# When the shared feed-forward unit of each block runs, and where its rows wait

### Which function is being tuned?

```python
x = x + gat(layernorm(x), adj)                 # sublayer A, per graph
xn = layernorm(x)
shared = gelu(xn @ W1s + b1s) @ W2s + b2s      # every token, 128 -> 512 -> 128
mask   = weights of the top 2 of 8 experts     # softmax(xn @ Wr), top_k
h      = gelu(einsum('bsd,edf->bsef', xn, W1p) + b1p)
routed = einsum(einsum(h, W2p) + b2p, mask)    # 512 wide
x = x + shared + routed                        # layer 0
x = x + gcn(layernorm(x), adj)                 # sublayer C, per graph
x = x + ffn_top2_of_8(layernorm(x))            # layer 1, 256 wide, no shared part
```

### What does the change do?

The shared unit of a block is given out by two rules in place of one. It is placed ahead of the F units of a beat, and counted among the 8 steps, when its number is under 3 plus the number of C blocks gathered so far; it is placed behind them when the count is still under 8. Its rows are stored to DRAM (`rows_d`, one store of 256 KB a block) after the transposing DMA for the logits, and are read from there by a transposing DMA into the ring of four `xs_t` that the F units use. `xt_f` has two buffers in place of three. Places of A's rows are reused only when that store is done too. The stream of steps is drained at the end of a beat that no beat with units follows.

```diff
-STEPS_IN_BEAT = 8
+STEPS_IN_BEAT = {"A": 8, "C": 8, None: 8}
+AHEAD = 3
...
-            steps = 0
-            if shared and part0.get(("A", shared[0]), t) + 4 <= t:
-                units_in[t].append(("S", shared.pop(0)))
+            steps, limit = 0, STEPS_IN_BEAT[SEQ[t][0] if SEQ[t] else None]
+            there = [b for b in shared if part0.get(("A", b), t) + 4 <= t]
+            for b in there:
+                if b < AHEAD + sum(kind == "C" for kind, _ in given):
+                    units_in[t].append(("S", b))
+                    shared.remove(b)
+                    steps += SH
             for l, g in ROUTES:
-                while ffn[l, g] and not scatters[l, g] and scattered_at[l, g] < t and steps < STEPS_IN_BEAT:
+                while ffn[l, g] and not scatters[l, g] and scattered_at[l, g] < t and steps < limit:
                     units_in[t].append(ffn[l, g].pop(0))
                     steps += (K0, K1)[l]
...
+            if shared and shared[0] in there and steps < limit:
+                units_in[t].append(("S", shared.pop(0)))
...
+    busy = [t for t in range(BEATS) if units_in[t]]
+    flush_after = {max(q for q, (n, _) in enumerate(STEP) if BEAT_OF[n] == t) for t in busy if t + 1 not in busy}
+    flush_after |= {LAST[UNIT_NO["F", *r, UNITS[r] - 1]] for r in ROUTES} | {len(STEP) - 1}
...
+        rows_d = [nc.dram_tensor(f"rows{b}", (BLK, 2 * D), F16, kind="Internal").ap() for b in range(NB)]
-        xt_f = [sb(f"xt_f{k}", [P, C, 2, P], F16) for k in range(3)]
+        xt_f = [sb(f"xt_f{k}", [P, C, 2, P], F16) for k in range(2)]
...
                 if name == "tr_f":
                     sp.wait_ge(ln_f.lo, b + 1)
-                    if b >= 3:
-                        sp.wait_ge(small_set, SMALL["logits_0", b - 3] + 1)
-                        sp.wait_ge(up, LAST[UNIT_NO["S", b - 3]] + 1)
-                    transposed(xt_f[b % 3], xhl_of(0, b), tr_f[b % 3])
+                    if b >= 2:
+                        sp.wait_ge(small_set, SMALL["logits_0", b - 2] + 1)
+                    transposed(xt_f[b % 2], xhl_of(0, b), tr_f[b % 2])
+                    need(sp, kept[b % 4], 16 * (b // 4))
+                    sp.dma_start(rows_d[b].rearrange("(c p) d -> p c d", p=P), xhl_of(0, b))\
+                      .then_inc(kept[b % 4], 16)
...
+            def rows_in_place(n):
+                u = units[n]
                 if n >= 4:
+                    sp.wait_ge(up, LAST[n - 4] + 1)
+                if u[0] == "S":
+                    sp.wait_ge(kept[u[1] % 4], 16 * (u[1] // 4 + 1))
+                    src = rows_d[u[1]]
+                else:
+                    _, layer, g, m = u
+                    r = route_no(layer, g)
+                    if m == 0:
+                        sp.wait_ge(scattered[r], 16 * 2 * COLS[layer, g])
+                    src = xs_d[r % XS][m * UNIT:(m + 1) * UNIT, :]
+                sp.dma_start_transpose(xs_t[n % 4][:], src).then_inc(xs_in[n % 4], 16)
...
                 if u[0] == "S":
-                    b = u[1]
-                    xt = xt_f[b % 3]
+                    xs = xs_t[n % 4]
                     if k == 0:
-                        pe.wait_ge(tr_f[b % 3], 16 * (b // 3 + 1))
+                        pe.wait_ge(xs_in[n % 4], 16 * (n // 4 + 1))
```

More of the change, by code:

```diff
@@ L210, in mk_adj_ffn_kernel @@
     STEP = [(n, k) for n, u in enumerate(units) for k in range(steps_of(u))]
-    flush_after = {LAST[UNIT_NO["F", *r, UNITS[r] - 1]] for r in ROUTES} | {len(STEP) - 1}
+    busy = [t for t in range(BEATS) if units_in[t]]
+    flush_after = {max(q for q, (n, _) in enumerate(STEP) if BEAT_OF[n] == t) for t in busy if t + 1 not in busy}
+    flush_after |= {LAST[UNIT_NO["F", *r, UNITS[r] - 1]] for r in ROUTES} | {len(STEP) - 1}
     def stream():
@@ L430, in mk_adj_ffn_kernel @@
         deg_eps, normed = sem("deg_eps"), sem("normed")
-        tr_f, tr_b, tr_g = sems("tr_f", 3), sems("tr_b", 2), sems("tr_g", 2)
+        tr_f, tr_b, tr_g = sems("tr_f", 2), sems("tr_b", 2), sems("tr_g", 2)
         small_set, small_got = sem("small_set"), sem("small_got")
@@ L440, in mk_adj_ffn_kernel @@
         xs_in = sems("xs_in", 4)
+        kept = sems("kept", 4)
         up, gelu, down, y_out, y_add = (sem(n) for n in ("up", "gelu", "down", "y_out", "y_add"))
@@ L484, in rows_gone @@
                 eng.wait_ge(scattered[route_no(*r)], 16 * 2 * COLS[r])
+                if was[0] == "A":
+                    eng.wait_ge(kept[was[1] % 4], 16 * (was[1] // 4 + 1))
         def last_step(layer, g):
@@ L580, in zero_rows, with rows_there @@
                              z.unsqueeze(1).to_broadcast([P, per, 2 * D])).then_inc(xs_zeroed[k], 16)
-            def slots_in(n):
-                _, layer, g, m = [u for u in units if u[0] == "F"][n]
-                r = route_no(layer, g)
+            def rows_in_place(n):
+                u = units[n]
                 if n >= 4:
[L587 to L590, removed]
+                    sp.wait_ge(up, LAST[n - 4] + 1)
[9 more added lines that the diff above has]
+                sp.dma_start_transpose(xs_t[n % 4][:], src).then_inc(xs_in[n % 4], 16)
+            def rows_there(n, t):
+                u = units[n]
+                if u[0] == "S":
+                    return SEQ.index(("A", u[1])) + 2 < t
+                return SCATTERED_BY[u[1:3]] < t
             def transposed(dst, src, done):
@@ L641, in _ @@
                     if k == 0:
-                        while loaded < sum(u[0] == "F" and SCATTERED_BY[u[1:3]] < BEAT_OF[n] for u in units[:n + 3]):
-                            slots_in(loaded)
+                        while loaded < min(n + 3, len(units)) and rows_there(loaded, BEAT_OF[n]):
+                            rows_in_place(loaded)
                             loaded += 1
@@ L1214, in up_product @@
                 if u[0] == "S":
-                    b = u[1]
-                    xt = xt_f[b % 3]
+                    xs = xs_t[n % 4]
                     if k == 0:
-                        pe.wait_ge(tr_f[b % 3], 16 * (b // 3 + 1))
-                        if b == 0:
+                        pe.wait_ge(xs_in[n % 4], 16 * (n // 4 + 1))
+                        if u[1] == 0:
                             pe.wait_ge(w_lo, PIECES)
-                    pe.matmul(h[:], w1s_h[:, k, :], xt[:, :, 0, :], start=True, stop=False)
-                    pe.matmul(h[:], w1s_l[:, k, :], xt[:, :, 0, :], start=False, stop=False)
-                    pe.matmul(h[:], w1s_h[:, k, :], xt[:, :, 1, :], start=False, stop=True).then_inc(up, 1)
+                    pe.matmul(h[:], w1s_h[:, k, :], xs[:, 0, :], start=True, stop=False)
+                    pe.matmul(h[:], w1s_l[:, k, :], xs[:, 0, :], start=False, stop=False)
+                    pe.matmul(h[:], w1s_h[:, k, :], xs[:, 1, :], start=False, stop=True).then_inc(up, 1)
                     return
@@ L1226, in up_product @@
                 r = route_no(layer, g)
-                f = KIND_NO[n]
-                xs = xs_t[f % 4]
+                xs = xs_t[n % 4]
                 if k == 0:
@@ L1231, in up_product @@
                         pe.wait_ge(r_slot, SLOT * r + 14)
-                    pe.wait_ge(xs_in[f % 4], 16 * (f // 4 + 1))
+                    pe.wait_ge(xs_in[n % 4], 16 * (n // 4 + 1))
                     _, experts[n] = nc.values_load_multi_w_load_instructions(
```

### What does the profiler show before the change?

The page is one execution under the profiler, slowest core; times in us unless marked ns, Lnnn a source line. Parts: engine busy times, 40 slices in busy tenths (PEclk is TensorE's granted clock), DMA queues, the critical chain, the costliest instruction groups (busy, mean ns, idle before and its releaser), DMA issues.

```text
span 1015.2 us, 23019 instructions
## 1 busy us (share of the span) xinstructions
PE 778.3 (77%) x7786; PEld 674.0 (66%) x7786; DVE 478.8 (47%) x1814; ACT 416.6 (41%) x704; POOL 594.2 (59%) x617
## 2 busy tenths in 40 slices
PE   6974777999999999799898798879609978108700
PEld 2342565899999998699888787878609867107700
DVE  3283976574454753656556445656463332201111
ACT  1131533555555555456555445547414633003300
POOL 2000265037550377748761877667778777777775
PEclk9695988999999999899999999879859979658955
DMA  3257256444553243446664366369438688337722
GB/s 90 85 144 211 71 145 140 106 113 117 111 99 60 56 106 103 94 95 116 121 132 92 96 124 117 97 111 208 118 78 172 158 175 158 101 76 155 186 72 72
DMA packets 252032, 118.75 MB, mean 117 GB/s; under 512 B 163173, under 2 KB 241034, under 8 KB 251927
## 3 DMA queue, kind: packets, MB, share of 16 engines
q1 hardware_dynamic: 235542, 83.71, 39.2%
q0 software_dynamic: 16384, 33.59, 12.5%
HBM read 32.30 MB, written 51.38 MB: 82 GB/s over the span
## 4 chain that ended last, share of the span: by engine, by line
POOL 36%; issue 11%; PE 8%; DVE 2%; DMA 2%; ACT 1%; POOLq 0%; SPq 0%; ACTq 0%
POOL gy L714 20%; POOL xs L699 14%; PE ps_y L1281 4%; POOL rs_b L689 1%; POOL rs_g L689 1%; PE ps_h L1241 1%; DMA xs_t<-xs 1%; PE ps_h L1243 1%; PE ps_h L1242 1%; DMA gy<-ys,slot_u 1%; DMA ys<-ysb 0%; PE ps_y L1272 0%; PE ps_s L1205 0%; DMA xs<-xhl,slot_u 0%; DVE X L917 0%
## 5 line engine op out<-in xcount | busy, mean ns | idle before, releaser
L714 POOL DMA_INDIRECT gy<-ys,slot_u x256 | 253.1, 989 | 124.5 <-issue 74.1
L699 POOL DMA_INDIRECT xs<-xhl,slot_u x256 | 257.8, 1007 | 76.4 <-issue 75.3
L804 ACT ACTIVATE hid<-ps_h 128x512 f32<-128x512 f32 x304 | 178.2, 596 | 286.5 <-PE ps_h L1243 212.9
L1281 PE MATMUL ps_y<-w2p,hid 128*128 x1280 | 181.7, 288 | 2.1 <-ACT hid L804 2.1
L1281 PEld LDWEIGHTS ps_y<-w2p,hid 128*128 128x128 f32 x1280 | 161.5, 197 | 10.4 <-issue 2.5
L1241 PE MATMUL ps_h<-xs_t,w1p_h 128*128 128x128 f16 x640 | 120.4, 223 | 21.7 <-ACT hid L804 16.4
L1241 PE MATMUL ps_h<-xs_t,w_h 128*128 128x128 f16 x320 | 66.4, 237 | 89.9 <-DMA xs_t<-xs 87.7
L1242 PE MATMUL ps_h<-xs_t,w1p_h 128*128 128x128 f16 x640 | 120.3, 223 | 0.0
L1243 PE MATMUL ps_h<-xs_t,w1p_l 128*128 128x128 f16 x640 | 120.3, 223 | 0.0
L1281 PE MATMUL ps_y<-w,hid 128*128 x640 | 94.4, 295 | 2.4 <-ACT hid L804 2.4
L1241 PEld LDWEIGHTS ps_h<-xs_t,w_h 128*128 x320 | 33.7, 105 | 92.8 <-issue 91.8
(11 more groups left out here) (221 smaller groups left out, 1638.9 us busy)
## 6 DMA issues: line engine op xcount, KB each, us to landing
ys<-ysb SPq DMA_DIRECT2D x80, 256.0 KB
xs<-adj_b SPq DMA_DIRECT2D x9, 1024.0 KB, 6.0
X<-in_x SPq DMA_DIRECT2D x16, 256.0 KB, 3.3
xs<-xhl,slot_u POOLq DMA_INDIRECT x256, 2.2
gy<-ys,slot_u POOLq DMA_INDIRECT x256
result<-X SPq DMA_DIRECT2D x16, 256.0 KB
adj_a<-in_adj SPq DMA_DIRECT2D x16, 128.0 KB, 2.3
adj_b<-in_adj SPq DMA_DIRECT2D x32, 64.0 KB
```

What stands on the lines that cost most here:

```text
L699: pool.indirect_dma_start(xs_d[r % XS], bass.IndirectOffsetOnAxis(ap=slot_u[:, r, k, j:j + 1], axis=0), xhl_of(layer, START[layer, g] + j ...
L714: pool.indirect_dma_start(gy[:, n % 2, k, c, :], None, ys_d[layer, GROUP_OF[layer][b]], bass.IndirectOffsetOnAxis(ap=slot_u[:, r, k, c0 + ...
L804: act.activation(hid[b % 4][:], ps_h[b % 3][:], ACT.Gelu, scale=1.0 / WSCALE).then_inc(gelu, 1)
L1281: ins = pe.matmul(o, hid[q % 4][:, t], w, start=False, stop=last, skip_group_check=True)
```

### How fast was the old version?

| What | Value |
|---|---|
| median of three runs | 1009.8 us |
| the profiled execution's own time | 1017.1 us |
| its span in the profile | 1015.2 us |
| PE, DVE, ACT, POOL busy | 778.3, 478.8, 416.6, 594.2 us |
| mean granted TensorE clock | 0.875 of full |
| chain of waits: POOL, issue, PE | 36%, 11%, 8% of the span |
| POOL scatters (L699), 256 | 257.8 us, 1007 ns each |
| POOL gathers (L714), 256 | 253.1 us, 989 ns each |
| DMA packets, bytes | 252032, 118.75 MB |

### What happened to the run time?

Run time went up by 0.7%.

The change made the kernel 0.7% slower: 1018.8 us against 1011.6 us for the kernel before (medians of 20 runs each), ratio 1.007 with a 95% interval of 1.005 to 1.0091. The range of 938 to 1012 us did not hold it.

The account below looks back on a forecast made before the run. TensorE was taken to bound the kernel from 200 to 400 us, GpSimd from near 550 us to the end; six units (38 us) and 35 jobs (44 us) gave 1009.8 - 40 = 970 us, range 938 to 1012.

Parts of the forecast that it names:

- the early beats get shorter: Before the third group's end in layer 0, TensorE runs six fewer shared units, 6 to 7 us each, about 38 us.
- the stores and transposes hide: The added 16 stores and 16 transposes, beside queues at 0.3 to 0.7 of their capacity, should cost no visible time.
- six of them are about 38 us, so the gathers of C 7 start near 515 us: Six shared units fewer ahead of the third group's last unit: block 7's gathers for C start near 515 us, not 553.
- gains little: The fourth group's end in layer 0 still has nearly all shared units ahead, so it moves little; no size given.
- the way to the other side: Counted units delay two groups: five beats cost 110 us, eleven save 72, ending near 1045 us; slower by over 1% 0.14.
- GpSimd has some 35 more jobs behind it: By the fourth group's end GpSimd has done some 35 more jobs, 1.25 us each, 44 us, which sets the end.

### Why was the prediction wrong?

The prediction was 970 us; the kernel took 1018.8 against 1011.6 before. The main cause of the slowdown is that shared units count among a beat's 8 steps: the third and fourth group of layer 0 then end two and five beats later, and the gather for block 12's C, which needs the fourth group, starts 37.6 us later, more than the work that GpSimd had done ahead by then could make good. (Times here are taken from the start of the sixth block's first norm, since the start of the program differs by some us from run to run: 590.4 us after it, 552.8 before the change.) With the counting line alone taken out, the changed kernel's ratio to the kernel before is 0.9985 (0.9953 to 1.0018) where it is 1.007 (1.005 to 1.0091) with it, and that gather starts at 552.0 us.

**Right in kind: the early beats get shorter.** In the 367 us after the sixth block's first norm GpSimd waited 105.2 us, against 133.5 before, and the norm of C for block 6 came 28.1 us earlier (387.1 us after it, against 415.2). All of that lead is gone again at block 7's gather.

**Right: the stores and transposes hide.** With the old plan and the new path the ratio was 0.9996 (0.9971 to 1.0021).

**Wrong: "six of them are about 38 us, so the gathers of C 7 start near 515 us".** They started at 556.0 us, against 553.3, and from the sixth block's norm that is 8.6 us later, not 38 earlier. The step took the price of a unit on TensorE for the time that goes when it is taken out, and the reason given was that TensorE is busy in every microsecond from 200 to 400 us while GpSimd is half idle. The rows show the first from 200 to 350 us only; from 350 to 400 GpSimd is busy 39.1 of 50 us. And a second limit stood right behind the first: a beat of A with 16 scatters needs 22.4 us on GpSimd, and two such beats went from 45.3 to 44.9 us when they had 8 steps in place of 12. The three beats from block 10 to block 13 took 74.4 us before, 74.4 with half of layer 0's scatters left out, 68.1 with the shared units late but not counted, and 60.8 with both. And TensorE has to wait for the third group's scattered rows: leaving five shared units, 33 us of work, out of the kernel before altogether moved this gather by only 7.8 us and made the kernel about 10 us faster (0.9901), while one wait of TensorE for these rows came to 24.1 us. With the units late but not counted, this gather came 11.1 us earlier. With the count the third group's last product ends 440.6 us after the sixth block's norm, 3.9 us later than before, and 32 scatters of layer 1, which the planner puts ahead of the gather, delay it by the rest.

**Wrong: the fourth group's end "gains little".** This step sets the outcome. The group's end came later, and block 12's gather with it, by 37.6 us. The five more beats were known, but the forecast priced this end by the shared units ahead of it alone, and left the beats to the way to the other side. In beats 24 to 26 of the changed plan the fourth group has no unit, and from beat 27 on one or two a beat, among the products of the blocks of C. TensorE runs them in that order. With five shared units left out of this stretch of the changed kernel, 33 us of work, the gather came only 6.5 us earlier, and TensorE stood 31.6 us at the rows of block 7's C.

**Half right: "GpSimd has some 35 more jobs behind it"** when the fourth group ends. By the planner 288 jobs stand ahead of block 12's gather, 256 before, so 32 more. From that gather to the end the kernel needed 316.6 us in place of 349.7, 33 us less, where the forecast had 44. But the gather was 37.6 us late, so the lead paid for most of the delay and no more: 4.5 us were left over at the end, of the 7 that the medians show. At the end it ran out of gathers once more and waited 15.3 us for the last group's results.

**Why late units bring nothing even uncounted.** The forecast counted no cost for the units where they went. Between the two gathers TensorE was busy 92.7 of 112.1 us before, so 19 us were free, and the five late units are 33 us. With them it is busy 120.0 of 122.4 us. The lead of 11.1 us at block 7 is 0.8 us at block 12, and the two kernels' times agree within 0.5%. With half of layer 0's scatters left out of both, the late kernel led by 12.5 us at block 7 and by 2.2 at block 12, and both took the same time (0.9699 and 0.9702 of the kernel before). That the full TensorE uses up the lead is read from its busy time; it was not tested by a run. That those scatters are worth 3% in the kernel before, where five of the shared units are worth 1%, had not been expected; whether it is GpSimd's time, the transfers or the waits for the rows stays open.

**The way to the other side**, five more beats at 22 us each (110 us) against 72 us saved in eleven earlier beats, near 1045 us, names what happened. Its net delay of 38 us agrees with the 37.6 us at block 12's gather, but by luck: the beats up to block 6's norm of C saved 28.1 us and not 72, and the stretch from there to that gather lost 65.7 us and not 110. What it left out is the tail, which gave back 33 us.

### What carries over to other kernels?

Before deferring work off a full engine, find out what else holds the same beats. An engine that is busy in every microsecond need not be the only limit. Leaving the work out entirely is the quickest test of what it is worth: here 10 us for 33 us of work, with a gap of TensorE in its place. When a quota is shared between urgent and deferrable work, follow the plan to the last thing that a later stage waits for: the deferred units took the places of the expert units that the next gather needed. Read a lead where it has to be cashed (here block 12's gather), not where it arises.

### What did the runs show of the hardware?

An engine's order can cost as much as its load. With five shared units left out of the changed kernel, TensorE stood 31.6 us at one product whose operand was not there, while the next step of the fourth group, whose rows it had already used at 549 us, stood behind it. The Trainium skill, PSUM — Partial Sum Buffer, section "Engine vs sequencer instructions", says that matmuls start and complete in program order; the trace agrees, with that wait.

Gaps made TensorE's next work dearer. After the change it waited 13.8 us ahead of 582 us. These are the stretches up to the gap, in it, just behind it and further on, as in the busy times by stretch above:

```profile
550.00:568.00 18.00, 18.00 (x149) 14.80 (x148) 1.28 (x4) 4.78 (x8) 13.73 (x15) 1.00 0.44 105
568.20:581.90 13.70, 0.00 (x0) 0.00 (x0) 5.25 (x22) 1.20 (x3) 10.69 (x12) 0.57 0.18 48
582.00:588.00 6.00, 6.00 (x44) 5.55 (x45) 2.75 (x10) 1.98 (x4) 3.78 (x4) 0.56 0.98 112
588.10:600.00 11.90, 11.61 (x116) 9.94 (x115) 4.80 (x21) 6.39 (x14) 8.73 (x9) 1.00 0.55 111
```

The granted clock was 1.00 (the level of 2.4 GHz) before the gap, 0.57 and 0.56 in it and behind it (near the level of 1.2 GHz), and 1.00 again from 588 us on. The 128x128 matmuls just after the gap took 0.32 us each in the records, against 0.22 us ahead of it. Over the whole run the granted clock hardly differs, 0.874 against 0.875.
